# A decoder layer on one core: w2 loaded and split within the head loop, and a new order of the first q and k loads

### What is the reference?

```python
def attn(x):                       # rotary q and k, slots, gated output
    q, k = rope(x @ Wq.T), rope(x @ Wk.T)
    v, g = x @ Wv.T, x @ Wg.T
    s = clip(x @ Ws1.T @ Ws2.T + bs2, -32, 32)
    enz, es = exp(-cumlogsumexp(s)), exp(s)
    A = where(causal, q @ k.T * DK**-0.5, 0)
    qv = softmax(enz * (A @ es))
    o = where(causal, (qv * enz) @ es.T, 0) @ v
    return (rmsnorm(o) * gn * g * sigmoid(g)) @ Wo.T

x = layernorm(x + attn(x))
x = layernorm(x + masked_cross_attention(x, ctx_2048, mask))
h = gelu(x @ w1 + b1)              # every token is selected
x = layernorm(x + (x + (h @ w2 + b2) * sigmoid(x @ router + rb)))
```

### What does the change do?

w2 gets a tile of its own, is loaded behind w1 without a wait, and is split in four parts at the ends of steps 8, 12, 16 and 20. The first pair's q and k weights come in two loads, one for each half of the contraction, each with q's and k's columns side by side (runs of 2 KB in place of 1 KB); both must land before q's copy. Later waits on `ld_w` count one load less. VectorE multiplies the first k by cos between the two halves of q's sin.

```diff
-        w2s = rot[:, 0:FT * D].rearrange("p (f d) -> p f d", d=D)
+        w2s = sb("w2s", [P, FT, D])
...
+        W2_UNITS = (8, 12, 16, 20)
...
-                sp.dma_start(raw_tiles[:, :, W_Q], by_tile[:, :, W_Q]).then_inc(ld_wq0, 16)
-                sp.dma_start(raw_tiles[:, :, W_K], by_tile[:, :, W_K]).then_inc(ld_w, 16)
+                for k in range(KT):
+                    sp.dma_start(raw_tiles[:, k, W_QK], by_tile[:, k, W_QK]).then_inc(ld_wq0[k], 16)
...
+                sp.dma_start(w2s[:, :, :], w2).then_inc(ld_w2, 16)
                 for p in range(1, PAIRS):
...
-                sp.wait_ge(pe_a, 2 * UNITS)
-                sp.dma_start(w2s, w2).then_inc(ld_w2, 16)
...
-                        pe.wait_ge(w2_ok, 2)
+                        pe.wait_ge(w2_ok, len(W2_UNITS))
...
-                act.wait_ge(ld_wq0, 16)
+                act.wait_ge(ld_wq0[0], 16)
+                act.wait_ge(ld_wq0[1], 16)
                 copy(wh[:, :, W_Q], raw_tiles[:, :, W_Q]).then_inc(wq_hi, 1)
-                split_k(0)
+                copy(wh[:, :, W_K], raw_tiles[:, :, W_K]).then_inc(wk_hi, 1)
...
+                def split_w2(part):
+                    if part == 0:
+                        act.wait_ge(ld_w2, 16)
+                    f = slice(2 * part, 2 * part + 2)
+                    copy(w2h[:, f, :], w2s[:, f, :]).then_inc(w2_hi, 1)
...
                     square_sums(u)
+                    if u in W2_UNITS:
+                        split_w2(W2_UNITS.index(u))
...
                 last_step()
-                act.wait_ge(ld_w2, 16)
-                for half in range(2):
-                    f = slice(half * FT // 2, (half + 1) * FT // 2)
-                    copy(w2h[:, f, :], w2s[:, f, :]).then_inc(w2_hi, 1)
                 square(UNITS - 1)
...
-                first_q_sin()
+                first_q_sin(64, 0)
                 times_cos(0, ps_k, kcos, pe_k, po_kr, ve_kcos)
+                first_q_sin(0, 64)
...
                     rotate_k(u + 1)
...
+                    if u in W2_UNITS:
+                        low_w2(W2_UNITS.index(u))
...
-                low_w2(0)
                 root(1, var1, root1, t_var1, t_root1)
                 inverse_root(LAST)
-                low_w2(1)
```

More of the change, by code:

```diff
@@ L62 @@
 W_Q, W_K, W_VG = slice(0, 2 * DK), slice(2 * DK, 4 * DK), slice(4 * DK, 8 * DK)
+W_QK = slice(0, 4 * DK)
 W_S, W_END = KT * W_TILE, KT * W_TILE + 2 * M
@@ L166, in decoder_layer @@
         ld_w, ld_wo = sem("ld_w"), sem("ld_wo")
-        ld_wq0, ld_ws0, ld_wv0 = sem("ld_wq0"), sem("ld_ws0"), (sem("ld_wv00"), sem("ld_wv01"))
+        ld_wq0, ld_ws0, ld_wv0 = (sem("ld_wq00"), sem("ld_wq01")), sem("ld_ws0"), (sem("ld_wv00"), sem("ld_wv01"))
         ld_x1, ld_xr, ld_mask, ld_cos = (sem("ld_" + n) for n in ("x1", "xr", "mask", "cos"))
@@ L731, in split_q @@
                 def split_q(p):
-                    act.wait_ge(ld_w, 16 * p + 16)
+                    act.wait_ge(ld_w, 16 * p)
                     after(act, pe_q, 4 * p)
@@ L1054, in low_x, with first_q_sin @@
                     ve.tensor_tensor(xl[:, :, t], xraw[:, :, t], xh[:, :, t].bitcast(F32), ALU.subtract).then_inc(done, 1)
-                def first_q_sin():
+                def first_q_sin(a, o):
                     ve.wait_ge(pe_q, 1)
-                    for a, o in ((64, 0), (0, 64)):
-                        ve.tensor_tensor(heads(qsin[o:o + 64, :]), heads(ps_q[a:a + 64, :]), sin[a:a + 64, :].unsqueeze(1).broadcast_to([64, 2, T]), ALU.mult).then_inc(ve_qsin, 1)
+                    ve.tensor_tensor(heads(qsin[o:o + 64, :]), heads(ps_q[a:a + 64, :]), sin[a:a + 64, :].unsqueeze(1).broadcast_to([64, 2, T]), ALU.mult).then_inc(ve_qsin, 1)
                 def first_q():
@@ L1438, in root, with low_w2 @@
                     po.tensor_tensor(out_root[:, b, tiles], var[:, b, tiles], con[:, C_HALF:C_HALF + TT][:, tiles], ALU.pow).then_inc(done, 1)
-                def low_w2(half):
-                    f = slice(half * FT // 2, (half + 1) * FT // 2)
-                    po.wait_ge(w2_hi, half + 1)
+                def low_w2(part):
+                    f = slice(2 * part, 2 * part + 2)
+                    po.wait_ge(w2_hi, part + 1)
                     po.tensor_tensor(w2l[:, f, :], w2s[:, f, :], w2h[:, f, :].bitcast(F32), ALU.subtract).then_inc(w2_ok, 1)
```

### What does the profiler show before the change?

One profiled execution on the slowest core, in us unless ns is written; L12 is line 12 of the kernel. 1 busy time (PEld: TensorE's weight loads), 2 busy tenths in 40 slices (PEclk: granted clock), 3 DMA queues, 4 the chain that ended last, 5 costly groups with the idle time before them and its releaser, 6 DMA issues.

```text
span 512.6 us, 11426 instructions
## 1 busy us (share of the span) xinstructions
PE 501.2 (98%) x3754; PEld 439.3 (86%) x3754; DVE 415.5 (81%) x880; ACT 327.5 (64%) x972; POOL 279.4 (55%) x280
## 2 busy tenths in 40 slices
PE   8999999999999999999999999999999998999995
PEld 7788888888888888888888888888888866889895
DVE  5878888888888888888888888888888989777575
ACT  5676767676767676767676767676767563725633
POOL 2675756575667566756675667566756565022020
PEclk9999999999999999999999999999999999999999
DMA  8590200020002000200020002000000020000001
GB/s 286 190 407 1 89 2 22 1 88 2 22 2 89 1 22 0 89 2 22 2 88 1 22 2 89 1 21 2 1 2 3 1 83 1 2 0 22 22 1 41
DMA packets 6169, 22.36 MB, mean 44 GB/s; under 512 B 608, under 2 KB 2144, under 8 KB 4576
## 3 DMA queue, kind: packets, MB, share of 16 engines
q1 hardware_dynamic: 6112, 21.64, 11.8%
HBM read 20.59 MB, written 1.05 MB: 42 GB/s over the span
## 4 chain that ended last, share of the span: by engine, by line
PE 91%; DVE 3%; POOL 2%; issue 1%; ACT 1%; DMA 1%; POOLq 0%; SPq 0%; ACTq 0%; DVEq 0%
PE ps L292 54%; PE ps L357 5%; PE ps L368 3%; PE ps L435 3%; PE ps L427 3%; PE ps L426 3%; PE ps L358 3%; PE ps L402 3%; PE ps L493 2%; PE ps L516 2%; PE ps L417 1%; PE ps L392 1%; PE ps L403 1%; PE ps L386 1%; PE ps L370 1%
## 5 line engine op out<-in xcount | busy, mean ns | idle before, releaser
L657 ACT ACTIVATE rot<-ps 64x256 f32<-64x256 f32 x190 | 85.2, 449 | 42.7 <-DVE rot L940 40.1
L292 PE MATMUL ps<-xh,wh 128*128 128x256 f32 x256 | 78.0, 305 | 0.9 <-DVE wl L1027 0.9
L1359 POOL TENSOR_TENSOR rot<-rot,con 128x256 f32<-128x256 f32 x64 | 47.5, 743 | 51.5 <-ACT rot L657 51.5
L292 PE MATMUL ps<-xh,wl 128*128 128x256 f32 x256 | 72.4, 283 | 0.0
L292 PE MATMUL ps<-xl,wh 128*128 128x256 f32 x256 | 72.3, 282 | 0.0
L1368 POOL TENSOR_TENSOR rstd<-ss,con 128x4 f32<-128x4 f32 x32 | 32.7, 1021 | 66.2 <-DVE ss L1001 66.1
L970 DVE RECIPROCAL enzT<-cum 128x256 f32<-128x256 f32 x32 | 56.1, 1753 | 1.1
L292 PE MATMUL ps<-wh,xh 128*128 128x512 f32 x128 | 55.6, 434 | 0.0
L292 PEld LDWEIGHTS ps<-xh,wh 128*128 128x128 f32 x256 | 48.8, 191 | 6.4 <-issue 6.4
L686 ACT ACTIVATE ee<-ps,nmx 128x64 f32<-128x64 f32 x128 | 38.5, 313 | 20.8 <-DVE nmx L982 20.7
L1363 POOL TENSOR_TENSOR rot<-rot 128x256 f32<-128x256 f32 x64 | 47.0, 734 | 8.5
(11 more groups left out here) (153 smaller groups left out, 1504.8 us busy)
## 6 DMA issues: line engine op xcount, KB each, us to landing
wraw<-w_pairs SPq DMA_DIRECT2D x7, 1088.0 KB, 5.1
woraw<-wo_pairs SPq DMA_DIRECT2D x8, 256.0 KB, 2.7
ctxf<-ctx_feat SPq DMA_DIRECT2D x1, 2048.0 KB, 7.8
ctxt<-ctx_tok SPq DMA_DIRECT2D x1, 2048.0 KB, 12.3
wraw<-w_pairs SPq DMA_DIRECT2D x4, 256.0 KB, 4.4
acc<-x_tok SPq DMA_DIRECT2D x1, 1024.0 KB, 8.0
w1raw<-w SPq DMA_DIRECT2D x1, 1024.0 KB, 14.2
rot<-w SPq DMA_DIRECT2D x1, 1024.0 KB, 4.9
```

The costliest lines, as they stand in the source:

```text
L292: mm = pe.matmul(o, a, b, start=first and n == 0, stop=last and n == len(ops) - 1)
L657: return act.activation(o, i, ACT.Copy)
L1359: po.tensor_tensor(ksin[:, c], swk[:, c], sin, ALU.mult).then_inc(po_ksin, 1)
```

### What were the times without the change?

| | |
|---|---|
| median of 3 runs | 514.84 us (514.24 to 514.85) |
| the profiled execution | 514.44 us, span 512.6 us |
| TensorE (PE) busy | 501.2 us, 98% |
| VectorE (DVE) busy | 415.5 us, 81% |
| ScalarE (ACT) busy | 327.5 us, 64% |
| GpSimd (POOL) busy | 279.4 us, 55% |
| granted TensorE clock | 0.998 |
| chain that ended last | PE 91%, DVE 3%, POOL 2%, issue 1%, ACT 1%, DMA 1% |

### Did it help?

The kernel needs nearly the same time, 0.16% more.

| | before | changed |
|---|---|---|
| median of 22 runs each | 514.9 us (514.03 to 515.36) | 515.87 us (514.29 to 517.64) |
| changed / before | | 1.0016, 95% interval 1.0009 to 1.0023 |
| the traced execution | 514.44 us, span 512.6 us | 514.58 us, span 512.8 us |

The changed kernel's times fall into clumps: 6 of its 22 runs lie between 514.29 and 514.70 us, 16 between 515.45 and 517.64 us. The mean granted TensorE clock of each run parts them too: 0.999 or 1.000 in all six, 0.991 to 0.997 in all sixteen. The traced execution is of the first clump, so its trace shows only a part of the loss.

What follows compares the result with a forecast made beforehand. The prediction took TensorE to bound the kernel over its long loop, busy 98% of the span. About -1.3 us in the turn and -0.1 at the start, about -1.4 us together, gave 513.5 us, range 512.6 to 514.7.

Steps and rivals of the forecast that it cites:

- The turn to the tail: Turn to the feed-forward part, 425 to 432 us: without w2's split there, 1.44 us off VectorE's chain, about 1.3 reaching TensorE.
- The split in the loop: Ends of four loop steps: w2's split, 0.6 us of ScalarE and about 1.2 us of GpSimd each, fits idle time, costing nothing.
- The start: First 17 us: q's copy needs both loads, 0.2 us of delay, against 0.30 us from k's earlier cos; net -0.1 us.
- the later landing of the second load: At the start, before q's copy: the second load was estimated to delay the copy by 0.2 us.
- k's earlier cos: At the start: k's cos 0.7 us earlier removes the 0.30 us ScalarE waited before k's swap.
- The other side as it was written: Second load 0.64 us later, GpSimd holding up VectorE in four loop steps: 516.2 us; slower by over 0.2%: chance 0.05.

### Why was the prediction wrong?

**Main cause.** A second wait written ahead of ScalarE's first operation put that engine's table load, 1.28 us, behind the arrival of the first weights. Before, it ran at 0.73 us while ScalarE waited for data; in the changed kernel it starts at 5.64 us and q's copy at 6.94 in place of 5.57 us. With both loads counted on one semaphore and one wait, and everything else of the change kept, the kernel took 512.96 us against 514.64 us for the kernel before; as changed it took 515.87 against 514.9 us. So the second wait is worth 1.68 + 0.97 = 2.65 us in this kernel (1.5 to 3.7 us if both 95% intervals are taken to their ends).

**The two halves of that cost.** The delay itself: TensorE starts its first projection at 8.43 us with two waits and at 6.92 us with one, 1.51 us apart in their traces, of which 0.22 us is when the loads happened to land (5.64 and 5.42 us). The rest is TensorE's clock. The delay lengthens the idle stretch between the warm-up matmuls and the first projection; in 16 of 22 runs the time was 515.45 us or more. A trace of such an execution shows the granted clock falling after the engine had gone idle, to 0.5 at the first projections (until about 11.6 us), and takes 1.27 us more than the trace of an execution whose projections all ran at full clock. What parts the two is how early the clock rose in the warm-up: where it rose before 5 us the warm-up ended at 5.82 us and the gap was 2.54 us; where it had not risen by the warm-up's end at 6.67 us the gap was 1.76 us. That this holds for the other runs is inferred from two traces and from the mean clock of every run (0.991 to 0.997 in those 16, 0.999 or 1.000 in the other six). With 18 warm-up matmuls in place of 12, and the table load left late, the kernel took 514.34 us; with 8, 516.53 us. In sum: 1.33 us of delay and 0.20 us in the loop, less 1.35 us in the turn, leave 0.18 us, and the clock takes some 1.3 us more in about three quarters of the runs: about 1.1 us on average, where the medians are 0.97 us apart.

**The turn to the tail: right.** The prediction took 1.3 us off the chain there, because GpSimd's subtraction of w2 held up a 128x2 operation of VectorE for 1.67 us that takes 0.23 us alone. The operation took 0.23 us in the changed kernel, and TensorE won 1.35 us in the turn. With w2's part alone the kernel took 513.4 against 514.64 us, 1.24 us less. That a GpSimd operation can block one of VectorE for its whole length is what the Trainium skill states in "SBUF — State Buffer", section "SBUF: two separate sides": certain operations of VectorE share a pair of ports with GpSimd under an exclusive lock. The trace of before agrees: VectorE's operation and GpSimd's ended together, at 427.68 and 427.65 us.

**The split in the loop: right.** It was said to cost nothing. ScalarE's part took 0.62 us and still left 1.63 us idle; TensorE waited 0.2 us between 28 and 400 us, as before; the loop as a whole came out 0.20 us longer in the trace.

**The start: the step that failed.** The prediction counted 0.2 us for the later landing of the second load, against 0.30 us won by k's earlier cos: -0.1 us net. The landing was no later than that, 5.64 against 5.57 us, though single landings differ by more from trace to trace. The 0.30 us were not won: ScalarE's wait ahead of k's swap is gone, but from the first projection to the first slot scores TensorE takes 11.04 us in place of 11.07. The step that failed, and cost the most, is that q's copy would begin when its loads had landed: it began 1.30 us after, with the table load in between. The trace of before had the table load at 0.73 us, ahead of the copy, and I did not ask what held it there. It is not in the program's text; it is put in ahead of the first activation. That is what the Trainium skill says in "ScalarE: Activation LUTs", section "Step-by-step: what each stage is for": the compiler places the load right before the activation that needs it. The trace agrees: the table load ends at 6.92 us and q's copy starts at 6.94 us. In the order as compiled, the second wait is an instruction of its own, and it stands ahead of the load; that is what held the load until 5.64 us. The same page, section "What ACT_TABLE_LOAD costs", gives about 1283 ns for the load; the trace has 1.28 us.

**The other side as it was written: wrong mechanism.** The prediction's 516.2 us rested on VectorE being held up in the loop; TensorE's waits there show nothing of it. The loss lay at the start, where that sum allowed 0.3 us, half of a landing 0.64 us later.

**Open.** What the larger loads and the new order of cos and sin are worth without the table load: 512.96 us (0.9951 to 0.9979 of before) with them and one wait, 513.4 us (0.9964 to 0.9983) with w2's part alone. The intervals overlap. The second wait put alone into the kernel before cost 0.44 us (515.08 against 514.64 us, ratio 1.0001 to 1.0019), not the 1.3 us expected; its trace shows the table load moved as in the changed kernel. Two differences are seen: there the clock was up at the first projections, after 1.17 us of idle time, and q's load landed 0.52 us earlier than in the trace of before, which leaves 0.77 of the 1.29 us. Whether they make up the whole difference was not isolated.

### What carries over to other kernels?

Before an engine's first real operation, look at what else stands there: setup that used to run during the first wait can be pushed behind it by one more wait. It then stands with its full length (here 1.28 us) between the arrival of the first data and their use; in time that was 0.44 us in one kernel and 2.65 us in the other. Let several loads count on one semaphore and wait once, and check in the timeline that the table load still starts at the beginning. When a change lengthens the gap between a warm-up and the first work, look at the clock of several executions, not of one trace, since the trace may be of the lucky kind.

### What was not expected of the hardware?

- TensorE's granted clock fell back to 1.2 GHz after a short gap: up at the end of the warm-up (7 matmuls in half a microsecond against 4 earlier), 2.54 us of idle time, then 0.5 through the first projections until about 11.6 us. With 1.46 us of idle time after a warm-up that had also ended at the fast rate, in the trace with both loads on one semaphore and one wait, it was up at the first projection. With 1.76 us, in the first trace of the changed kernel, it was up as well, but there the warm-up had run at the slow rate to its end. The Trainium skill, "TensorE: Matmul & The Clock Gate", section "HAM oscillation — how this bites in real kernels", describes work that resumes at the lower clock after a wait for data; the trace with 2.54 us of idle time agrees that it happens, once, at the start.
- An early rise of the clock can cost time: it ends a warm-up of fixed count sooner and so lengthens the gap behind it (2.54 against 1.76 us of idle time for first projections at 8.35 and 8.43 us).
- The landing of the same first load of q moved from 5.57 us (kernel before) to 4.60 us (w2's part alone) between traces. It changes the time by less than it moves: the slot scores came 0.39 us earlier for 0.97 us.
